# State-space pipeline: heads and new state of a chunk issued directly behind the next chunk's turns

### What does this kernel compute?

```python
zxbcdt = jnp.einsum('bld,ed->ble', xn, W_in)        # projections z, x, B, C, dt
...
conv = sum((xpad[:, k:k + L, :] * conv_w[:, k] for k in range(D_CONV))) + conv_b
xBC = jax.nn.silu(conv)
...
def step(state, inp):
    dA_t, dt_t, B_t, C_t, x_t = inp
    state = state * dA_t[:, :, None, None] + (dt_t[:, :, None] * x_t)[..., None] * B_t[:, None, None, :]
    y = jnp.einsum('bhpn,bn->bhp', state, C_t)
    return (state, y)
...
y = jnp.moveaxis(ys, 0, 1) + Dp[None, None, :, None] * xs
y = _rmsnorm(y * jax.nn.silu(z), gnorm_w, 1e-05)
return x + jnp.einsum('ble,de->bld', y, W_out)
```

### Which lines change?

In TensorE's list for a slot, `attend(n)` and `renew(n)` of chunk t - 8 move from behind the projections and the turned table to directly behind `prepare(t - 7)`. The means for the norms (`rows`, slot 1), the table's projections (`tab`, slot 3), the x projections (slots 3, 0 and 1) and `turned` (slot 3) then follow them. Nothing is added or removed, and the lists of the other engines and all waits are as they were.

```diff
@@ -1153,6 +1153,9 @@
                     means(to[:, :], [XT[k % NXT][:, q, :] for q in range(CH)]).then_inc(S["mean2_done"], 1)
                 if (n := chunk(t, 7)) is not None:
                     prepare(n)
+                if (n := chunk(t, 8)) is not None:
+                    attend(n)
+                    renew(n)
                 if t in row_slots:
                     to = bank(("rows", t))
                     for j, k in row_groups(t):
@@ -1180,9 +1183,6 @@
                     for c in range(NC_):
                         mm = pe.transpose(to[:, c * 64 + lo:c * 64 + hi], dtab[lo:hi, c * P:(c + 1) * P], ident[lo:hi, lo:hi])
                     mm.then_inc(S["turned_done"], 1)
-                if (n := chunk(t, 8)) is not None:
-                    attend(n)
-                    renew(n)
                 if (k := at(t, 4)) is not None:
                     to = bank(("cum", k))
                     pe.wait_ge(S["dt_in"], k + 1)
```

### What did one profiled run look like?

One profiled execution on the slowest core, in us unless ns is written; L12 is line 12 of the kernel. 1 busy time (PEld: TensorE's weight loads), 2 busy tenths in 40 slices (PEclk: granted clock), 3 DMA queues, 4 the chain that ended last, 5 costly groups with the idle time before them and its releaser, 6 DMA issues. The chain is left out here.

```text
span 6338.7 us, 61346 instructions
## 1 busy us (share of the span) xinstructions
PE 5339.6 (84%) x20843; PEld 2439.4 (38%) x20843; DVE 3949.7 (62%) x7267; ACT 2127.9 (34%) x3387; POOL 1302.1 (21%) x1066
## 2 busy tenths in 40 slices
PE   6999999996146889898898988379999990899999
PEld 2333333332133344343443434135555550344444
DVE  3666666664896788787888877146666650034555
ACT  1333233231003555555555555023332320232111
POOL 0000000000000011111111111388888800610000
PEclk9999999998567889898888988689999995999999
DMA  4234422202001233333333332211222210215675
GB/s 168 105 124 156 156 109 104 90 24 45 0 4 51 86 97 85 107 86 97 96 92 97 90 102 77 62 44 50 53 53 53 53 49 7 56 49 192 194 216 162
DMA packets 359431, 561.41 MB, mean 89 GB/s; under 512 B 112100, under 2 KB 186568, under 8 KB 358384
## 3 DMA queue, kind: packets, MB, share of 16 engines
q1 hardware_dynamic: 247848, 288.26, 15.8%
q0 software_dynamic: 77696, 200.59, 9.5%
q10 hardware_dynamic: 33480, 67.40, 2.9%
HBM read 310.46 MB, written 245.56 MB: 88 GB/s over the span
## 5 line engine op out<-in xcount | busy, mean ns | idle before, releaser
L2168 PE MATMUL tail_k_h<-tail_X,tail_w 128*128 128x512 f32 x2048 | 914.3, 599 | 92.8 <-ACT tail_H L2276 83.7
L1837 POOL DMA_INDIRECT tail_G<-table,tail_src_i x512 | 827.5, 1616 | 187.2 <-issue 154.2
L2276 ACT ACTIVATE tail_H<-tail_k_h,tail_b 128x512 f32<-128x512 f32 x512 | 349.0, 687 | 1089.3 <-PE tail_k_h L2168 1089.0
L2179 PE MATMUL tail_k_o<-tail_H,tail_w 128*128 128x512 f32 x1408 | 618.6, 592 | 0.0
L2168 PEld LDWEIGHTS tail_k_h<-tail_X,tail_w 128*128 128x128 f32 x2048 | 385.6, 191 | 567.6 <-issue 467.8
L1898 DVE TENSOR_TENSOR tail_hot<-tail_lanes,tail_digits 128x16384 bf16<-128x16384 bf16 x48 | 417.2, 8693 | 257.2 <-PE tail_k_counts L2156 249.7
L404 PE MATMUL conv_pH<-conv_Y,conv_ffn 128*128 128x512 f32 x1024 | 494.1, 614 | 4.4 <-DVE conv_Y L322 2.2
L1120 PE MATMUL ssm_k_y<-ssm_CB,ssm_xdt 128*64 128x128 f32 x2048 | 247.0, 332 | 225.2 <-DVE ssm_carried L922 225.2
L2179 PEld LDWEIGHTS tail_k_o<-tail_H,tail_w 128*128 128x128 f32 x1408 | 267.7, 190 | 337.3 <-issue 337.3
L550 ACT ACTIVATE conv_H<-conv_pH,conv_ffn_b 128x512 f32<-128x512 f32 x256 | 175.9, 687 | 468.8 <-PE conv_pH L404 468.5
L727 POOL DMA_INDIRECT vstart<-ssm_VT,ssm_first x128 | 138.6, 1083 | 810.7 <-DVE ssm_VT L1019 752.5
(11 more groups left out here) (386 smaller groups left out, 9021.0 us busy)
## 6 DMA issues: line engine op xcount, KB each, us to landing
running<-conv_nothing POOLq DMA_DIRECT2D x32, 3072.0 KB, 22.1
ssm_CB<-cumT SPq DMA_DIRECT2D x128, 512.0 KB, 5.0
early<-tail_YS ACTq DMA_DIRECT2D x88, 512.0 KB
tail_YE<-early SPq DMA_DIRECT2D x22, 2048.0 KB, 15.2
ssm_EB<-ecumT SPq DMA_DIRECT2D x224, 128.0 KB, 3.9
tail_ge<-gates SPq DMA_DIRECT2D x22, 1024.0 KB, 9.0
conv_X<-x POOLq DMA_DIRECT2D x16, 1024.0 KB
t<-conv_X SPq DMA_DIRECT2D x16, 1024.0 KB, 4.0
```

The costliest lines, as they stand in the source:

```text
L1837: pool.indirect_dma_start(G[u][:, c, :], None, D["table"], bass.IndirectOffsetOnAxis(ap=src_i[u][:, c:c + 1], axis=0), bounds_check=M - 1, ...
L2168: mm = pe.matmul(k_h[m % 3][:, :], w1[:, x, k, f * P:(f + 1) * P], X[j % 2][:, k, :], start=(k == 0), stop=(k == CH - 1))
L2179: mm = pe.matmul(k_o[o][:, :], w2[:, x, f, o * P:(o + 1) * P], H[x % 2][:, f, :], start=(f == 0), stop=(f == FT - 1))
L2276: act.activation(H[x % 2][:, f, :], k_h[m % 3][:, :], ACT.Gelu, bias=b1[:, x, f:f + 1]).then_inc(M_["gelu_in"], 1)
```

### How long did it take before?

| what | value |
|---|---|
| median of 3 runs | 6337.31 us (6332.92 to 6338.64) |
| profiled execution | 6340.53 us, its span 6338.7 us |
| heads' matmuls of `attend` (L1120), 128 chunks | start from 2045.8 to 3974.6 us |
| TensorE busy, 3000 to 3250 us | 221.94 of 250 us, granted clock 0.89 |
| VectorE busy, 3000 to 3250 us | 200.64 of 250 us |
| ScalarE busy, 3000 to 3250 us | 142.39 of 250 us |
| granted clock, 3040 to 3045 us / 3050 to 3055 us | 0.60 / 0.53 |
| TensorE's wait for the carried state (L1120 on L922), 2700 to 4000 us | 146.9 us in 21 waits |

### What did the forecast say?

The prediction took the stage's path across TensorE, ScalarE and VectorE as the bound, with no work removed. Periods growing by 10 to 14 us, 31 x 11.5 or about 360 us in all, gave 6700 us, range 6560 to 6820.

### Faster or slower?

Run time went up by 7.3%.

The changed kernel took 6799.41 us (median of 4 runs, 6797.4 to 6805.79) against 6337.98 us before: the ratio is 1.0726, 95% interval 1.0713 to 1.074. The profiled execution's span is 6796.0 us.

The account below looks back on a forecast made before the run.

Parts of the forecast that it names:

- The path: State-space stage: slot 1's means and last x projections, then ScalarE's `se`, then VectorE's state, for which TensorE stands 6.95 us in slot 2.
- The turned table of slot 3: Slot 3: `turned` delayed by about 3 us, so VectorE makes the state of slot 0 at about 3032, not 3029.0.
- The means of slot 1: Slot 1: TensorE waits some 5 us for the state, then 3.5 us of heads; means start 10 us later.
- The size put on the clock: Slot 1: in part of the periods 5 us of idling lowers the clock, stretching heads and means by 3 to 5 us.
- nothing is gained in slot 2: Slot 2: nothing stood ahead of the heads, so the wait of 6.95 us for the carried state isn't relieved.
- slips don't add up from tile to tile: Across periods: VectorE's slack during the z projections stops the slip from adding up.
- the cost per period: State-space stage: each period grows by 10 to 14 us; 31 x 11.5 is about 360 us.
- The way to the other side: VectorE runs ahead, short waits keep the clock up, about 4 us per period returns: 6205 us; faster given 0.04.

### Why was the prediction right, and where it was short?

The main cause: a tile of 512 tokens has four slots, 0 to 3, one for each chunk, and in slot 1 of every tile TensorE's list now has heads that wait for the carried state ahead of the means for the norms and the last x projections. ScalarE stands for those means (12.72 us where it was 1.69) and comes to `se`, the exponentials with which VectorE scales what goes into the state, 7.8 us behind them in both kernels; VectorE stands for `se` before it can make the state that TensorE's heads of slot 2 wait for. In one period the means started 12.5 us later and the heads of slot 2 13.3 us later. With the early heads in slot 1 alone the kernel took 6662.56 us (before, beside it: 6342.95), 320.9 of the 454.5 us that the stage grew; with them in all other slots 6444.63 us, 101.1 of them; with the means alone put back ahead of the heads 6527.93 us.

- The path was said to run from the means of slot 1 through ScalarE's `se` and VectorE's state to the heads of slot 2. That was right. VectorE's wait for `se` went from 2.55 to 11.88 us, and `se` and the heads of slot 2 moved by the same 13.3 us.
- The turned table of slot 3 was said to make VectorE about 3 us late, up to the state of slot 0. Both moved by 2.9 to 3.0 us.
- The means of slot 1 were said to slip by 10 us (a wait of some 5 us, then 3.5 us of heads), and 3 to 5 us more where the clock falls. The wait was 5.69 us, and with the heads at half speed (granted clock 0.50 behind the wait) the slip was 12.5 us. The forecast of the means' start adds 3032 and 3.5 to 3035.7 where it is 3035.5; nothing hangs on it. The size put on the clock was right too: heads, new state and means of slot 1 took 10.5 us where they had taken 7.1.
- That nothing is gained in slot 2 was right: the wait there did not shrink but went from 6.95 to 10.62 us. The time between the means and the state of slot 2 belongs to the other engines, and TensorE now has 3.5 us less to do in it.
- That slips don't add up from tile to tile held: apart from its two ends the stage shows periods of 73.4 to 74.9 us in one kind (60.5 before) and of 76.7 to 78.8 us in the other (62.4 before), and the late ones are no longer than the early ones.
- Too small was the cost per period: 11.5 us were put in the sum for 31 periods, 360 us; it was 14.3 us in 31.75, 454.5 us, and so the kernel took 6799 us where 6700 were forecast. Two terms were mis-sized. The forecast read one period of 60.5 us and took all for its like, but every second one is of another kind, with a carried state in slot 0 as well. The wait of slot 0 in every second period (2.45 us, then heads at half speed, 0.70 us for a row of the timeline that takes 0.44 us at full speed) was left out of the sum, and with it VectorE's wait for the cumulated sums behind the later projections (3.37 us in the period read). And the clock was put at 3 to 5 us in part of the periods, while a wait ahead of the heads lowered it in each of the two periods read, for about 3 us in each. With slots 3, 0 and 2 alone early the stage grew by 101 us, 3.2 us per period.
- The way to the other side, short waits that leave the clock up, did not come about, since the order set the number of waits up from 32 to 80 and shortened none. Its price of about 4 us per period was near: with matmuls on constants in its wait the kernel before took 6224.06 us, 3.8 us less per period of the stage.

The clock is a part of the loss and not its main cause. With matmuls on constants in the waits of both orders, the stage was still 385.6 us longer in the changed one. At least 69 us are the clock, and about 160 us by an estimate that counts the stretches in which the filled changed kernel still ran at the lower level. The trace's windows behind a wait show a granted clock of 0.50, those of steady work 1.00. These are the two levels, 1.2 and 2.4 GHz, that the Trainium skill gives (TensorE: Matmul & The Clock Gate, The HAM clock gate), and the trace agrees.

### What carries over to other kernels?

In an engine that works strictly in the order of its list, put work that others wait for ahead of work that itself waits. Find out what each engine's next long wait depends on, and follow it across engines back to the instruction that starts it; here it was eight small matmuls whose reader, ScalarE, had everything else queued behind them. An instruction may only be moved forward past independent work if its own operands are there by then: heads whose state comes 2.3 to 5.7 us later turn that work into waiting.

### What did the hardware show unexpectedly?

TensorE's clock was low behind a wait of 2.45 us (the first row of the heads' matmuls took 0.70 us and the window from 3030 to 3035 us shows 0.50), but behind one of 2.34 us the heads began at full speed, at 0.44 us, and the window from 3045 to 3050 us shows 0.50 again. With slot 1 alone left as before, a wait of 2.45 us too was followed by heads at 0.44 us. So the length of the wait alone does not tell what the clock does behind it. Filling its 7 us wait of slot 2 with 14 matmuls on constants took 1.9% off the kernel before.

A stall far behind the stage changed with the number of matmuls ahead of it. In the final stage, ahead of the last counting matmul and behind rolled loops and branches, TensorE stood for 188.6 us in the kernel before with nothing to wait for in the profile. In the changed kernel with its waits filled (4 to 18 matmuls on constants in each) it stood for 54.3 us, and that pair shows as:

```profile
PE tail_k_counts L2236 <- issue: 188.6, 1, 188.6
```

for the kernel before, and for the filled changed kernel

```profile
PE tail_k_counts L2240 <- issue: 54.3, 1, 54.3
```

All kernels with 20843 matmuls in the trace showed 185.1 to 188.6 us and the kernel before with its wait filled (21739) 191.1 us. The filled changed kernel (22571) showed 54.3 us, and the one with the heads early in slot 1 alone and its waits filled (22315) 54.4 us. During the stall the DMA queue that the profile calls `instruction` was busy (packets, MB, share of the 16 engines), in the kernel before from 5224 to 5412 us with

```profile
q8 instruction: 60, 0.98, 2.4%
```

and in the filled changed kernel from 5488 to 5543 us with

```profile
q8 instruction: 6, 0.10, 0.8%
```

It was 59 to 61 packets in each of the six long stalls and 6 in both short ones; in two other stretches of 188 us of the kernel before, from 5000 and from 5414 us, it was 7 and 3. So instructions are loaded during the long stall. The Trainium skill (Runtime: NRT & Kernel Launch, Instruction fetch mechanics) says that a taken branch to a target outside the pages already fetched has to fetch its target first; the packets agree with such a stall in kind. The source of that stage is the same in all these kernels; that its place in the stream of code decides how much is fetched is not shown. The difference was worth some 130 us of the total, about 2%: a total hides such a thing, and the length of the stage does not.
